# A convolution block on eight cores: raw rows in another buffer, a maximum on TensorE, a warm-up, and loads and last stores in another order

## The edit

- The raw rows of strip 1 are loaded into the buffer of the second image's chunks (`att_in`), without a wait for strip 0's normalisation; those chunks are loaded after strip 1 is normalised.
- The maximum over partitions is two matmuls with a VectorE reduction between them, in place of GpSimd's `partition_all_reduce`.
- `WARM = 11` matmuls whose result nothing reads follow the scale on TensorE.
- Strip 0: VectorE computes the odd columns directly from the raw rows (`normalise_odd`), the low weights come before the columns' low parts, the E and O columns later; ScalarE scales the weights before it normalises.
- Loads: outer taps ahead of raw rows, taps and mixing constants from SyncE's queue, the second image's first three chunks ahead of the last pixel tiles.
- Work of strips 1 and 2 on VectorE and ScalarE is put in another order.
- The last strip's tiles are stored in two halves, the even rows first.

```diff
-    k0 = FUSE_FIRST if s % T == 2 else FUSE_LATER
+    k0 = 6 if s == 2 else FUSE_FIRST if s == T + 2 else FUSE_LATER
...
-BEFORE = 3, 7, 11
-A_CHUNKS = {(2, 4): (0,), (2, 5): (1,), (2, 6): (2,), (2, 7): (3,), (2, 8): (4, 5)}
+BEFORE = 2, 7, 10, 11
+WARM = 11
+X_SLOTS = {2: (2, 3, 5), T + 2: (1, 2, 5)}
+A_CHUNKS = {(2, 0): (0, 1), (2, 4): (2,), (2, 5): (3,), (2, 6): (4,), (2, 7): (5,)}
...
+        def store_rows(eng, i, odd, parts):
+            image, tile = divmod(i, TILES)
+            done = [n for n in range(NQ) if unit_at(S - 1, n) // TA == i % TPS and unit_at(S - 1, n) % 2 == odd]
+            eng.wait_ge(out_ready, NQ * (S - 1) + 1 + max(done))
+            for part, k, ch in parts:
+                eng.dma_start(out_v[image, k, ch, TA * tile + odd:TA * tile + TA:2, :],
+                              xr[part, load_of(i) % R, :].rearrange("c (p n) -> c p n", p=TA)[:, odd:TA:2, :]).then_inc(x_stored[i % STORES], 16)
...
+        def raw_of(s):
+            return raw_1 if s == 1 else z_f[:, s % 2 if s else 1, :, :]
...
-            load_raw(sp, 0, (1,))
             (wf: outer taps)
+            load_raw(sp, 0, (1,))
             (ef)
+            sp.dma_start(taps[:, :, :], tap.rearrange("p (n t) -> p n t", t=NT)).then_inc(taps_loaded, 16)
             (m_base)
+            sp.dma_start(cst[:, MIX:NCONST], consts[:, MIX:NCONST]).then_inc(mix_loaded, 16)
             for n in range(R + len(EARLY[0])):
                 if n == 1:
                     load_raw(sp, 1)
                 if n == R - 6:
-                    load_raw(sp, 2)
                     sp.wait_ge(att_stat, CHUNKS)
                 if n == R - 3:
+                    load_raw(sp, 2)
+                    for k in range(3):
+                        load_chunk(sp, 1, k)
                     load_raw(sp, 3)
                     sp.wait_ge(static_low, 5)
                 load_x(n)
-            for k in range(3):
-                load_chunk(sp, 1, k)
+            load_raw(sp, 4)
...
-            pool.wait_ge(mags_ready, 1)
-            nc.gpsimd.partition_all_reduce(magmax[:, :], mags[:, :], 128, MAX).then_inc(mags_max, 1)
+            nc.gpsimd.memset(zx[:, XS, :, :], 0.0).then_inc(z_cleared, 1)
             pool.wait_ge(mid_loaded, 32)
             nc.gpsimd.tensor_tensor(wf[:, XS, 0:4:3, :], wf[:, XE, 0:4:3, :], wf[:, XO, 0:4:3, :], ALU.add).then_inc(edge_sums, 1)
...
+            pool.wait_ge(z_rest, 4)
             nc.gpsimd.tensor_tensor(eab, ef[:, :, 0:4:2, :], ef[:, :, 1:4:2, :], ALU.add).then_inc(edge_sums, 1)
...
             att_root_of(0)
-            normalise(0, 0)
-            odd_columns(0)
-            act.wait_ge(z_mid, 1)
-            direct_high(0, XS)
             act.wait_ge(scale_ready, 1)
             act.wait_ge(edge_sums, 1)
             scaled(w_hi[:, JA, :, 0, 0, :], wf[:, :, 0, :], static_high)
             scaled(w_hi[:, JB, :, 0, 1, :], wf[:, :, 3, :], static_high)
+            normalise(0, 0)
+            act.wait_ge(z_mid, 1)
+            direct_high(0, XS)
...
+            def normalise_odd():
+                dve.wait_ge(raw_loaded[0], 64)
+                dve.wait_ge(z_cleared, 1)
+                for ix, a, b, r0, r1 in normalise_jobs(0):
+                    last = nc.vector.tensor_scalar(zx[a:b, XS, r0:r1, 1 - ix:MW - ix], z_f[a - 64 * ix:b - 64 * ix, 1, r0:r1, 5 - 2 * ix:5 - 2 * ix + 4 * NW - 3:4],
+                                                   scl[a - 64 * ix:b - 64 * ix, 0:1], shf[a - 64 * ix:b - 64 * ix, 0:1], ALU.mult, ALU.add)
+                last.then_inc(z_mid, 1)
...
+            dve.wait_ge(mags_turned, 1)
+            link(nc.vector.tensor_reduce(magmax[0:2, 0:1], fus[0:2, 0, 0:128], AX.X, ALU.max))
+            link(nc.vector.tensor_scalar(magdiag[0:2, :], c("unit")[0:2, 0:2], magmax[0:2, 0:1], float(NPOS), ALU.mult, ALU.mult), mags_top)
             dve.wait_ge(mags_max, 1)
+            link(nc.vector.tensor_copy(magmax[:, :], fus[:, 1, 0:2]))
...
-            normalise_rest()
-            direct_columns(0, XE)
-            direct_low(0, XS, z_ready)
-            kernel_pre(0)
-            direct_columns(0, XO)
+            normalise_odd()
             (low parts of the outer taps, JA and JB)
+            kernel_pre(0)
+            direct_low(0, XS, z_ready)
+            normalise_rest()
+            dve.wait_ge(z_norm, 2)
+            direct_columns(0, XE)
+            direct_columns(0, XO)
...
+            pe.wait_ge(mags_ready, 1)
+            nc.tensor.matmul(fus[0:2, 0, 0:128], mags[:, :], c("unit"), start=True, stop=True).then_inc(mags_turned, 1)
+            pe.wait_ge(mags_top, 1)
+            nc.tensor.matmul(fus[:, 1, 0:2], c("ones")[0:2, :], magdiag[0:2, :], start=True, stop=True).then_inc(mags_max, 1)
             att_group_of(0)
             att_all_of(0)
             hidden_of(0)
+            pe.wait_ge(scale_ready, 1)
+            for n in range(WARM):
+                nc.tensor.matmul(fus[:, 1, 0:128], c("ag"), c("ones"), start=True, stop=True)
```

More of the change, by code:

```diff
@@ L91 @@
 FUSE_FIRST, FUSE_LATER = 5, 2
-CONST = (("ag", 128), ("az", 128), ("ac", 128), ("ones", 128), ("w1", HID), ("b1", HID), ("w2", NT * HID), ("b2", NT), ("delta", ATT),
+CONST = (("ag", 128), ("az", 128), ("ac", 128), ("ones", 128), ("w1", HID), ("b1", HID), ("w2", NT * HID), ("b2", NT), ("delta", ATT), ("unit", 128),
          ("gx", 128), ("fw", 128), ("eye", 128), ("fb", 1))
@@ L180, in build @@
         wab = sb("wab", [128, 3, 2, 256])
+        raw_1 = att_in[:, :, :].rearrange("p k n -> p (k n)")[:, 0:ZI * ZC].rearrange("p (i n) -> p i n", i=ZI)
         first = xr[:, R - 6:R - 3, :].rearrange("p s n -> p (s n)")
@@ L226, in build @@
         magmax = sb("magmax", [128, 2])
+        magdiag = sb("magdiag", [128, 2])
         conv = ps("conv", [128, -(-NK // PAIR), 512])
@@ L251, in build @@
         mags_ready = sem("mags_ready")
+        mags_turned = sem("mags_turned")
+        mags_top = sem("mags_top")
         mags_max = sem("mags_max")
@@ L289, in build @@
         z_top = sem("z_top")
+        z_cleared = sem("z_cleared")
         z_mid = sem("z_mid")
@@ L328, in store_part @@
                           xr[part, load_of(i) % R, :].rearrange("c (p n) -> c p n", p=TA)).then_inc(x_stored[i % STORES], 16)
+        def store_rows(eng, i, odd, parts):
[5 more added lines that the diff above has]
+                              xr[part, load_of(i) % R, :].rearrange("c (p n) -> c p n", p=TA)[:, odd:TA:2, :]).then_inc(x_stored[i % STORES], 16)
         def load_chunk(eng, image, k):
+            if image and k < 3:
+                eng.wait_ge(z_norm, 4)
             if image and k >= 3:
@@ L341, in rows_of @@
             return [(lo[h], hi[h] - lo[h]) for h in range(2)]
+        def raw_of(s):
+            return raw_1 if s == 1 else z_f[:, s % 2 if s else 1, :, :]
         def load_raw(eng, s, halves=range(2)):
             image, t = divmod(s, T)
-            if s == 1:
-                eng.wait_ge(z_norm, 2)
-            elif s > 1:
+            if s > 1:
                 eng.wait_ge(z_cols, s - 1)
@@ L355, in load_raw @@
                     at = 32 * h + 16 * l
-                    eng.dma_start(z_f[at:at + 16, 0 if s and s % 2 == 0 else 1, i0:i0 + n, 2:2 + W],
+                    eng.dma_start(raw_of(s)[at:at + 16, i0:i0 + n, 2:2 + W],
                                   raw_v[image, 1 - h, l, 0:ATT, p0:p0 + n, :]).then_inc(raw_loaded[s % 2], 16)
@@ L452, in _ @@
             for s in range(S):
-                if 0 < s < S - 3:
+                if s == 2:
+                    for k in range(3, CHUNKS):
+                        load_chunk(sp, 1, k)
+                if 1 < s < S - 3:
                     load_raw(sp, s + 3)
@@ L459, in _ @@
                         load_x(n + R)
-                if s == 2:
-                    for k in range(3, CHUNKS):
-                        load_chunk(sp, 1, k)
                 done = [u for units in fusions(s) for u in units if u[1] % TA == TA - 1]
@@ L471, in _ @@
                         load_x(n)
[L473 to L476, removed]
+            for odd in range(2):
+                for i in range(TPS * (S - 1), TPS * S):
+                    store_rows(sp, i, odd, (idt_parts[0], att_parts[0]))
             for k in range(STORES):
-                sp.wait_ge(x_stored[k], 64 * (B * TILES // STORES))
+                sp.wait_ge(x_stored[k], 64 * (B * TILES // STORES + sum(i % STORES == k for i in range(TPS * (S - 1), TPS * S))))
         def zero_edge_rows(s):
@@ L574, in _ @@
             load_raw(act, 0, (0,))
-            act.dma_start(taps[:, :, :], tap.rearrange("p (n t) -> p n t", t=NT)).then_inc(taps_loaded, 16)
-            act.dma_start(cst[:, MIX:NCONST], consts[:, MIX:NCONST]).then_inc(mix_loaded, 16)
             def scaled(dst, src, done):
@@ L586, in normalise @@
                 act.wait_ge(att_scales, image + 1)
+                if s == 1:
+                    act.wait_ge(z_norm, 2)
                 for i, a, b, r0, r1 in normalise_jobs(t):
@@ L590, in normalise @@
```

(71 more changed lines are left out.)

## The program it belongs to

```python
v = group_norm(x, 32 groups)                        # two channels a group
att, idt = v[:, :16], v[:, 16:]
h1 = gelu(att.mean((2, 3)) @ w1.T + b1)
k = (h1 @ w2.T + b2).reshape(B, 16, 3, 3)           # a 3x3 depthwise kernel per image
out = conv13x13(att, lk_filter) + depthwise3x3(att, k)
out = concat([out, idt], 1)
x = x + einsum("bchw,oc->bohw", out, fusion_w) + fusion_b
```

## Where the time went without the edit

| | before |
|---|---|
| time, median | 344.77 us |
| the profiled execution's own time | 346.02 us |
| its span on the slowest core | 344.2 us (all cores 340.6 to 344.2) |
| mean granted TensorE clock of the cores | 0.992 to 0.997 |
| PE busy | 300.1 us (87%) |
| DVE, ACT, POOL busy | 208.7, 165.6, 138.1 us |
| HBM read and written | 36.26 and 18.87 MB |
| last scale of image 0 (`shf`, DVE) begins | 24.01 us |
| PE idle in 24 to 35 us; 40 to 100 us; 100 to 150 us | 10.40; 0.00; 2.90 us |
| last evacuation (`xr`, DVE) begins | 335.95 us |

### Profiler output for the unedited kernel

How to read it: one execution, slowest core, us unless ns; L and a number is a source line. 1 busy time by engine, 2 the same in 40 slices (tenths; PEclk the granted TensorE clock), 3 DMA queues, 4 the chain that set the end, 5 groups by cost and what they waited for, 6 DMA issues and landing times.

```text
span 344.2 us, 6758 instructions; the slowest of 8 cores (340.6 to 344.2 us)
## 1 busy us (share of the span) xinstructions
PE 300.1 (87%) x2670; PEld 246.8 (72%) x2670; DVE 208.7 (61%) x406; ACT 165.6 (48%) x194; POOL 138.1 (40%) x85
## 2 busy tenths in 40 slices
PE   0020899999999989999999999999999999999990
PEld 0020455556988868878988988999888888888870
DVE  2668989999578365375478787433544534444371
ACT  1025985392966452851862935749376061050020
POOL 3005062738735333697535661475632713000000
PEclk9999999999999999999999999999999999999998
DMA  7998995899427785599799999793059553453446
GB/s 167 275 292 127 191 186 91 164 231 205 60 69 189 187 166 149 150 217 211 188 191 201 250 188 192 196 197 52 2 139 211 135 146 84 116 141 90 116 114 183
DMA packets 42271, 55.58 MB, mean 161 GB/s; under 512 B 4352, under 2 KB 40192, under 8 KB 42240
## 3 DMA queue, kind: packets, MB, share of 16 engines
q1 hardware_dynamic: 40768, 53.31, 69.8%
q10 hardware_dynamic: 1472, 1.85, 1.8%
HBM read 36.26 MB, written 18.87 MB: 160 GB/s over the span
## 4 chain that ended last, share of the span: by engine, by line
PE 84%; DVE 6%; DMA 4%; issue 1%; SPq 1%; ACT 1%; DVEq 0%; ACTq 0%
PE conv L1130 51%; PE fus L1202 18%; PE conv L1156 12%; DMA xr<-in_x 4%; PE fus L1156 2%; DVE zx L874 1%; SPq L334 1%; DVE a_stats L764 1%; DVE xr L935 1%; DVE w_lo L823 1%; DVE z_lo L879 1%; PE conv L1202 0%; ACT zx L606 0%; DVE y L913 0%; PE small L1094 0%
## 5 line engine op out<-in xcount | busy, mean ns | idle before, releaser
L1130 PE MATMUL conv<-z_hi,w_lo 128*128 128x192 f16 (+1 forms) x720 | 177.9, 247 | 0.0
L1130 PE MATMUL conv<-z_lo,w_hi 128*128 128x192 f16 (+1 forms) x720 | 177.9, 247 | 0.0
L1130 PE MATMUL conv<-z_hi,w_hi 128*128 128x192 f16 (+1 forms) x720 | 177.8, 247 | 0.0
L644 ACT ACTIVATE xr<-y 32x384 f32<-32x384 f32 x92 | 50.5, 549 | 111.4 <-DVE y L913 100.8
L1130 PEld LDWEIGHTS conv<-z_lo,w_hi 128*128 128x128 f16 x720 | 70.3, 98 | 12.4 <-issue 12.4
L1130 PEld LDWEIGHTS conv<-z_hi,w_hi 128*128 128x128 f16 x720 | 70.5, 98 | 7.3
L935 DVE SCALAR_TENSOR_TENSOR xr<-fus,bias,rest 128x384 f32<-128x384 f32 x94 | 56.7, 613 | 30.2 <-PE fus L1202 29.5
L1202 PE MATMUL fus<-xr,wx 128*128 128x384 f32 x188 | 72.1, 496 | 1.8 <-DVE xr L935 1.8
L1130 PEld LDWEIGHTS conv<-z_hi,w_lo 128*128 128x128 f16 x720 | 70.3, 98 | 0.0
L593 ACT ACTIVATE z_f<-z_f,shf,scl 64x2112 f32<-64x2112 f32 (+2 forms) x30 | 50.8, 1704 | 2.1 <-DVE shf L799 1.5
L771 DVE BATCH_NORM_STATS2 x_stats<-xr 96x6 f32<-96x512 f32 x72 | 43.7, 672 | 0.5 <-DMA xr<-in_x 0.5
(11 more groups left out here) (119 smaller groups left out, 248.5 us busy)
## 6 DMA issues: line engine op xcount, KB each, us to landing
xr<-in_x SPq DMA_DIRECT2D x60, 288.0 KB, 7.5
out<-xr SPq DMA_DIRECT2D x46, 288.0 KB, 3.7
rest<-in_x SPq DMA_DIRECT2D x48, 96.0 KB, 2.8
out<-xr SPq DMA_DIRECT2D x46, 96.0 KB, 3.6
z_f<-in_x SPq DMA_DIRECT2D x32, 132.0 KB, 7.5
xr<-in_x SPq DMA_DIRECT2D x6, 384.0 KB, 11.1
att_in<-in_x SPq DMA_DIRECT2D x6, 384.0 KB, 8.4
xr<-in_wbase SPq DMA_DIRECT2D x1, 1024.0 KB, 16.7
```

The source lines that it names most:

```text
L644: last = nc.scalar.activation(dst, src, ACT.Copy)
L1130: ins = nc.tensor.matmul(dst[:, :, n0:n1], w, z[:, par, j, e, p:p + NR, n0 + m:n1 + m], start=(first and i == 0 and n == 0), stop=(last an ...
```

## Timing with the edit

Change in run time: -1.2%.

| | before | after |
|---|---|---|
| time, median of 5 runs each | 344.77 us | 340.88 us |
| ratio to before, 95% interval | | 0.9882 (0.9861 to 0.9903) |
| the profiled execution's own time | 346.02 us | 340.53 us |
| its span on the slowest core | 344.2 us | 338.7 us |
| spans of the eight cores | 340.6 to 344.2 us | 334.4 to 338.7 us |

The kernel is 1.2% faster, 3.9 us by the medians; 9 us had been forecast. The two profiled executions lie 5.5 us apart, because that of before was 1.25 us above its median; so the profiles are read for places, and the medians for sums.

The account below looks back on a forecast made before the run. TensorE, almost gapless from 35.8 us, was taken to set the end through its convolution's begin, its pace and the stores after; -6 -2.3 -1.5 +2 = -7.8, with chunk statistics -9, gave 336 us, between 332 and 340.5.

Parts of the forecast that it names:

- The start: Head: with the maximum on TensorE, GpSimd adds the outer taps at 20.5 us; convolution begins near 29.5 us, about 6 us sooner.
- The pace: First convolution matmuls: some 15 start 0.32 us apart, not 0.17, costing 2.3 us, which the warm-up should move into idle time.
- a wait of 1.5 us behind the first twelve matmuls: After TensorE's first 12 matmuls: E and O columns follow later on VectorE, an estimated 1.5 us given back.
- The statistics that must keep up: Pixel statistics, which filled VectorE until the second strip's end, must now keep up: perhaps 0.5 us given back.
- The chunk statistics: Third strip: better spread chunk statistics take about 1 us more from TensorE's waits.
- The end: Last strip's stores: even rows first leaves half the 4.35 us issue behind the last evacuation, 1.5 us saved.
- The feared wait of 10 us: Third strip: reordered tiles and second-image chunks come late for the statistics, TensorE waits some 10 us; about 346 us.

## Review

### Why the prediction was wrong

The kernel gained 3.9 us where 9 were forecast. The main cause is in the head: the convolution's start is set by VectorE's chain of work up to the thirteenth matmul, so the third strip (strip 2) began 3.4 us sooner where 6.8 had been forecast, and the faster pace of the first twelve matmuls, 2.3 us of that forecast, brought nothing. What the kernel gained comes from two places, each shown by taking it back: the half-tile stores at the end bring 2.6 us (343.51 us without them), and the maximum on TensorE, in place of GpSimd's partition reduction, brings 2.1 us (342.96 us without it). Some of that was lost again because the raw rows of strip 2 were moved behind three pixel tiles: with that move alone undone the kernel took 339.02 us, so it costs 1.9 us. Each of these prices is a difference of medians whose intervals reach 0.6 to 0.8 us either way, so it is good to about 1 us. What remains fits the better spread chunk statistics (0.65 us in the traces, below), which no run takes back alone.

**The slowest core, for which the forecast had no term.** The time is that of the slowest core, and the change drew the cores apart. In ten runs of the kernel before, the fastest core's span was 340.3 us and the slowest's 343.0 us (medians); in four of the change 333.9 and 338.9 us. The mean core gained 5.4 us (341.6 to 336.2 us), the slowest 4.1 us. In the profiled execution the slowest core had lost most behind the raw rows of strip 2: 253.2 us from the third strip to the last evacuation, where cores without a wait took 250.3 us. With these rows early the spans were 333.7 and 337.2 us.

**The start, forecast at 6 us for TensorE's first matmul.** The mechanism was right: GpSimd's sum of the outer taps was held by an idle time behind its partition reduction, and moved from 28.3 to 19.2 us on core 1, the slowest in both profiles. The size was off: the first matmul came 4.1 us sooner on the median core (34.62 to 30.51 us). Behind the scales VectorE's work was estimated at 4.1 us (1.2 for the odd columns, 1.9 for the low weights, 1 for the low part). On core 1 the odd columns took 2.08 us, and ahead of them the small product for the pooled mean took 1.36 us in place of 0.23 us. That product ended with GpSimd's sum of the edge weights, which the change lets run at 23.5 us, in the middle of VectorE's chain: on six cores it took 1.4 to 2.4 us and ended within 0.05 us of that sum; on the two cores where the sum was done by about 24.3 us it took 0.23 and 0.26 us. Core 7, first GpSimd, then VectorE:

```profile
21.93 2.34 POOL L579 TENSOR_TENSOR xr<-xr 128x1024 f32<-128x1024 f32 x1 [2.42 <-DMA xr<-in_wbase]
```

```profile
24.06 0.23 DVE L827 TENSOR_SCALAR pw<-cst,pooled 128x8 f32<-128x8 f32 x1
```

With that sum left out the product took 0.23 us on all eight cores, and from the shift of the scales to the thirteenth matmul it was 10.1 us on each, in place of 10.1 to 12.2 us (median 11.4). The Trainium skill (SBUF — State Buffer, "SBUF: two separate sides") has VectorE and GpSimd share a pair of ports as an exclusive lock: of a GpSimd operation and a VectorE operation that needs the pair, the one that starts first holds it for its whole instruction while the other stands still; the ends that coincide on six cores agree with it. The scales, too, could have come sooner: VectorE's steps for the maximum stand ahead of the last chunk's statistics, and the shift began at 23.7 us on the median core, with the maximum on GpSimd at 21.6 us.

**The pace, forecast at 2.3 us.** This step failed. The first matmuls did run at 0.17 us apart instead of 0.32, and it brought nothing, because the thirteenth matmul needs the low part of the E columns, which VectorE's unbroken chain gives at 35.3 us on core 1. TensorE waited there 1.7 to 2.3 us. Without the warm-up the same twelve matmuls took 4 us instead of 2, the thirteenth began at 34.98 against 35.01 us on the median core, and the kernel took 340.22 us against 340.88 us, no difference by their intervals. The forecast did name a wait of 1.5 us behind the first twelve matmuls, but added it to a gain of pace that it had already consumed: the mark to forecast was the thirteenth matmul, not the first. Together start, pace and wait were to bring 6.8 us to the third strip; 3.4 came.

**The statistics that must keep up, forecast at 0.5 us back.** The size, 0.5 us, fits some of the cores, but the cause was another. What TensorE ran into in the third strip is a chain that starts with the raw rows of strip 2. ScalarE waited 1.9 to 6.0 us for them and began to normalise them at 51.4 to 56.3 us, in the kernel before at 46.2 to 49.8 us; the shift for the fused bias follows 38.3 to 38.6 us after, on every core, and the shared product behind the same wait held VectorE's statistics. Where TensorE had come early and the rows late, it waited: 1.3 us for the statistics on core 1, 0.3 to 1.0 us for the shift on cores 3 to 6. That the start of the convolution moved ahead by 3 us while this chain moved the other way was not in the sum. With the raw rows loaded early again, no core waited for the shift, and the kernel took 339.02 us. The chain can also swallow a better start: with the third strip 1.5 us sooner (GpSimd's sum of the edge weights left out) the time stayed at 340.92 us. No run has both edits, so what that start is worth with the rows early is not shown.

**The chunk statistics, forecast at 1 us.** TensorE's wait of 1.1 us for them (at 111.6 us on core 1) is gone on all cores; cores without a wait on the chain of the raw rows go from 250.97 to 250.33 us between third strip and last evacuation, so 0.65 us. This is read from the traces alone.

**The end, forecast at 1.5 us.** It brought 2.6 us: the issue ends 1.1 instead of 3.1 us behind the last evacuation, and the end follows 3.6 instead of 4.5 us behind the issue (338.7 - 335.15 and 344.2 - 339.66). The forecast had only the first of these.

The feared wait of 10 us for pixel tiles in another order did not come; the tiles made VectorE wait 0.9 and 0.7 us on core 1.

### What to carry to other kernels

Forecast a head by the first instruction that cannot start without the slowest engine's last piece, not by the first instruction of the engine to be filled: a faster clock or an earlier start inside a wait is worth nothing. When one engine is made earlier, list what it will meet next, and check the side chains that had slack before; a load put back in a queue "because there is time" may start one of them. With in-order engines, follow a late transfer through every instruction that stands behind its first user, on each engine.

### What the runs showed of the hardware

- GpSimd stood idle 12.3 us in the kernel before (core 1), and 10.3 us with the maximum put back on it (core 5), behind a partition reduction whose row shows 0.38 and 0.37 us. Part of this is the wait for the taps, which landed at about 21.1 and 20.3 us (an estimate: the start of the last issue and the longest landing); 7.2 and 6.3 us are left in which the profile shows nothing to wait for. The result of the reduction was not late: on core 0 with the maximum put back VectorE used it at 16.95 us, 0.8 us behind the reduction's row, and GpSimd's next operation came at 26.48 us. The Trainium skill (GPSIMD Engine Reference, "Instruction dispatch") speaks of about 6 us, without a row in the profile, for the first call of a freshly loaded routine; the 7.2 and 6.3 us lie near it, but over the sixteen cores 4.4 to 10.0 us are left, and no run here shows whether it is that. The same maximum by two matmuls and VectorE's steps between took 2.3 us (15.53 to 17.86 us on core 1).
- A wait of TensorE can be followed by a slower clock. On core 5 of the changed kernel the 2.3 us wait at 32.4 us, behind the twelfth convolution matmul, was followed by a granted clock of 0.57 (1.2 GHz most of the time), and its first two strips took 51.6 us where the other seven took 49.6 to 50.0 us. Cores 2, 3 and 7 waited as long there and kept the clock. The stretches of core 5 (stretch, length, PE busy and count, granted clock, DMA share, GB/s):

```profile
32.00:36.00 4.00, 1.67 (x11) 1.00 1.09 185
36.00:40.00 4.00, 4.00 (x16) 0.57 1.09 219
40.00:44.00 4.00, 4.00 (x27) 1.00 1.09 208
```

The Trainium skill (TensorE: Matmul & The Clock Gate, "HAM oscillation") says that waits between bursts of matmuls can put the clock back to its lower level; core 5 agrees, and the three cores that waited as long without it show that this wait alone does not decide it. Core 5 is no exception: in the five traces that keep the warm-up and the maximum on TensorE (the change, and the changed kernel with the shared product first, the edge sum left out, the raw rows early or the last tiles whole) 10 of 40 cores ran ten matmuls at the slower pace behind this wait, 0.32 us apart, which costs about 1.6 us; each had waited 2.3 us. Without the warm-up, where TensorE waited only 0.4 to 0.8 us there, no core had more than four such matmuls behind it, and the third strip began between 79.5 and 81.1 us. So the warm-up, which gained nothing, may have cost some cores time; one trace without it does not show that.
- In the head the granted clock is no guide to the pace. On core 1 of the kernel before it reads 1.00 from 36 to 40 us, while the matmuls of 384 columns start 0.32 us apart; later, from 41 us, they start 0.17 us apart. There the pace is read from the starts.
